# The bias of the residual down projection, written into its PSUM bank by ScalarE instead of added by a TensorE matmul

**Profile.** The page is one execution under the profiler, slowest core; times in us unless marked ns, Lnnn a source line. Parts: engine busy times, 40 slices in busy tenths (PEclk is TensorE's granted clock), DMA queues, the critical chain, the costliest instruction groups (busy, mean ns, idle before and its releaser), DMA issues. The chain is left out here.

```text
span 434.5 us, 8178 instructions
## 1 busy us (share of the span) xinstructions
PE 402.9 (93%) x2365; PEld 321.8 (74%) x2365; DVE 324.6 (75%) x1141; ACT 302.0 (70%) x614; POOL 289.3 (67%) x300
## 2 busy tenths in 40 slices
PE   4699999999999999988999999999999999999950
PEld 3567767777777777765887888888877899999950
DVE  4655777778887777776418999999993688988760
ACT  2467777887777777777657788788776967657620
POOL 3415578887777777775550476666667479999864
PEclk9999999999999999999999999999999999999985
DMA  5645133444111111400023242333111232343201
GB/s 188 248 147 176 48 112 136 141 158 155 64 62 55 55 32 31 127 6 8 8 58 121 81 107 86 90 110 101 54 37 38 82 95 97 111 135 97 87 36 48
DMA packets 26514, 39.42 MB, mean 91 GB/s; under 512 B 4656, under 2 KB 9905, under 8 KB 26470
## 3 DMA queue, kind: packets, MB, share of 16 engines
q1 hardware_dynamic: 21412, 34.35, 24.3%
q0 software_dynamic: 4096, 4.08, 3.2%
q10 hardware_dynamic: 962, 0.47, 0.4%
HBM read 22.10 MB, written 21.23 MB: 100 GB/s over the span
## 5 line engine op out<-in xcount | busy, mean ns | idle before, releaser
L1068 POOL DMA_INDIRECT moe_dram<-e_out,s_in x64 | 66.8, 1044 | 52.4 <-ACT e_out L1017 36.3
L213 POOL DMA_INDIRECT slots_dram<-rows,slot_all x64 | 63.3, 989 | 39.4 <-DVE slot_all L658 24.8
L178 PEld LDWEIGHTS bank<-res_out,h 128*128 128x128 f32 x480 | 62.1, 191 | 5.0 <-ACT h L164 0.3
L178 PE MATMUL bank<-res_out,h 128*128 128x128 f32 x480 | 62.8, 275 | 0.1
L164 ACT ACTIVATE h<-bank,vecs 128x512 f32<-128x512 f32 x64 | 43.1, 684 | 27.8 <-PE bank L159 27.8
L375 PE MATMUL bank<-probT,x_in 128*128 128x512 f32 x128 | 57.8, 593 | 0.8 <-issue 0.8
L512 ACT ACTIVATE prob<-bank,nmax 128x512 f32<-128x512 f32 x64 | 43.9, 688 | 18.1 <-DVE nmax L619 18.1
L1215 POOL TENSOR_SCALAR res<-y,mean,rs 128x128 f32<-128x128 f32 x64 | 54.3, 860 | 2.7 <-issue 2.3
L1006 ACT ACTIVATE h<-bank,vecs 128x512 f32<-128x512 f32 x64 | 43.9, 689 | 14.5 <-PE bank L957 8.3
L619 DVE TENSOR_REDUCE nmax<-bank 128x1 f32<-128x512 f32 x64 | 43.8, 690 | 6.5 <-PE bank L366 6.5
L1109 DVE TENSOR_TENSOR hL<-h,hH 128x512 fp32r<-128x512 f32 x64 | 45.9, 717 | 2.2
(11 more groups left out here) (158 smaller groups left out, 1017.6 us busy)
## 6 DMA issues: line engine op xcount, KB each, us to landing
slots_dram<-empty_t SPq DMA_DIRECT2D x4, 1056.0 KB, 6.6
s_in<-slots_dram SPq DMA_DIRECT2D x16, 264.0 KB, 2.7
xt_in<-x_T SPq DMA_DIRECT2D x16, 256.0 KB, 2.8
x_in<-x_tok SPq DMA_DIRECT2D x16, 256.0 KB, 2.6
moe_dram<-zero_t SPq DMA_DIRECT2D x4, 1024.0 KB
moe<-moe_dram SPq DMA_DIRECT2D x16, 256.0 KB, 2.9
out<-res SPq DMA_DIRECT2D x16, 256.0 KB, 2.0
wi_in<-inter_w SPq DMA_DIRECT2D x8, 256.0 KB, 3.1
```

The lines of the kernel that those rows point to most:

```text
L178: mm = pe.matmul(R, h2[:, u, c, j * P:(j + 1) * P], res_out[:, c], start=False, stop=(c == IC - 1), skip_group_check=True)
L213: po.indirect_dma_start(out=slots_dram, out_offset=bass.IndirectOffsetOnAxis(ap=slot_all[:, b, j:j + 1], axis=0), in_=rows[:, b, j], in_of ...
L1068: po.indirect_dma_start(out=moe_dram, out_offset=bass.IndirectOffsetOnAxis(ap=s_in[:, t % RING, j, D:D + 1].bitcast(U32), axis=0), in_=e_o ...
```

**Old kernel.**

| what | before |
|---|---|
| median of 3 runs (lowest to highest) | 437.84 (436.46 to 438.17) |
| the profiled execution's own time | 436.64 |
| its span in the profile | 434.5 |
| TensorE matmul busy, share of the span | 402.9, 93% |
| VectorE busy | 324.6, 75% |
| ScalarE busy | 302.0, 70% |
| GpSimd busy | 289.3, 67% |

**Computes.**

```python
rh = gelu(attn_out @ res_inter_w + res_inter_b)        # 128 -> 512
res_mlp_out = rh @ res_output_w + res_output_b         # 512 -> 128, bias per column
coef = softmax(attn_out @ res_coef)
out = res_mlp_out * coef[:, :1] + moe_out * coef[:, 1:] + residual
```

**Modification.** The pair and its matmul go. The bias is loaded once, broadcast to all 128 partitions (`bias_rows`, 128x128). ScalarE copies it into the bank (`bias_in`, 128x512, one for each of batches 0 to 14; `last_bias`, 128x128, four for batch 15), and the down projection accumulates upon it: the first of its matmuls waits for `bias_set`. The ScalarE writes stand at fixed places in ScalarE's order of work: those of batches 0 and 1 after the last `o_copy` of attention, that of batch 2 after `res_high` of batch 2, that of batch 3 after the first three `weigh` and `res_high` of batch 5, and those of batches 4 to 14 in the step before their down projection, after the third gelu. The transposes and the output projection that use banks 4 to 7 open and close one accumulation group per bank instead of one per quarter. The diff, cut:

```diff
...
-        ones_pair = sb("ones_pair", [P, P], F32R)
-        bias_pair = sb("bias_pair", [P, J, D], F32R)
+        bias_rows = sb("bias_rows", [P, D])
...
@@ -167,10 +172,7 @@
         def res_down(pe, b, u, k, j):
 
             if j == 0:
-                if not isinstance(b, int) or b >= 4 + KEPT:
-                    pe.wait_ge(y1_ready, J * (b - 3))
-                pe.matmul(psum[4 + k][:], ones_pair[:], bias_pair[:].rearrange("p j d -> p (j d)"),
-                          start=True, stop=False, skip_group_check=True)
+                pe.wait_ge(bias_set, b + 1)
             R = psum[4 + k][:, j * D:(j + 1) * D]
             for c in range(IC):
                 if j == 0:
@@ -183,12 +185,33 @@
         def last_down(pe, b, u, j):
             if j == 0:
                 pe.wait_ge(h2_ready, IC * (b + 1))
+            pe.wait_ge(bias_set, b + j + 1)
             R = psum[j][:, 0:D]
-            pe.matmul(R, ones_pair[:], bias_pair[:, j], start=True, stop=False, skip_group_check=True)
             for c in range(IC):
                 mm = pe.matmul(R, h2[:, u, c, j * P:(j + 1) * P], res_out[:, c], start=False,
                                stop=(c == IC - 1), skip_group_check=True)
             mm.then_inc(last_done, 1)
+
+        def bias_in(act, b, k):
+            if b < KEPT:
+                act.wait_ge(probT_ready, J * NB)
+            elif b == KEPT:
+                act.wait_ge(r1_ready, J * NB)
+            elif b == 3:
+                act.wait_ge(sT_ready, NT)
+            elif b == 4:
+                act.wait_ge(eT_ready, NT)
+            elif b == 5:
+                act.wait_ge(e_ready, NT)
+            else:
+                act.wait_ge(y1_ready, J * (b - 3))
+            act.activation(psum[4 + k][:].rearrange("p (j d) -> p j d", j=J),
+                           bias_rows[:].rearrange("p (a d) -> p a d", a=1).broadcast_to([P, J, D]), ACT.Copy)\
+                .then_inc(bias_set, 1)
+
+        def last_bias(act, j):
+            act.wait_ge(h2_ready, IC * (NB - 1) + j + 1)
+            act.activation(psum[j][:, 0:D], bias_rows[:], ACT.Copy).then_inc(bias_set, 1)
...
-                sp.dma_start(bias_raw[:], res_out_b).then_inc(res_w_loaded, 16)
+                sp.dma_start(bias_rows[:], res_out_b[0:1].broadcast_to([P, D])).then_inc(bias_loaded, 16)
...
                         for k in range(J):
-                            mm = pe.transpose(psum[4 + j % 2][:, k * P:(k + 1) * P],
-                                              prob[:, j, k * P:(k + 1) * P], ident)
+                            mm = pe.matmul(psum[4 + j % 2][:, k * P:(k + 1) * P],
+                                           prob[:, j, k * P:(k + 1) * P], ident, is_transpose=True,
+                                           start=(k == 0), stop=(k == J - 1), skip_group_check=True)
                         mm.then_inc(t_done, 1)
...
                         mm = pe.matmul(psum[6][:, j * D:(j + 1) * D], oT[:, j * P:(j + 1) * P], w_vp[:],
-                                       start=True, stop=True)
+                                       start=(j == 0), stop=(j == J - 1), skip_group_check=True)
...
                 pe.wait_ge(res_loaded, 16)
-                pe.wait_ge(prep_w, 11)
+                pe.wait_ge(prep_w, 3)
...
                 o_copy(NB - 1, 1)
+                act.wait_ge(bias_loaded, 16)
+                bias_in(act, 0, 0)
+                bias_in(act, 1, 1)
                 xnT_copy(NB - 2, 0)
...
                 xnT_copy(NB - 1, 1)
                 res_high(act, 2, 0)
+                bias_in(act, 2, 2)
                 for c in range(IC):
...
                 z_low(0, 0)
-                ve.wait_ge(res_w_loaded, 32)
+                ve.wait_ge(res_w_loaded, 16)
...
-
-                ve.tensor_copy(bias_hi[:], bias_raw[:]).then_inc(prep_w, 1)
-                ve.wait_ge(prep_w, 4)
...
-                ve.tensor_copy(bias_pair[:].rearrange("p j d -> p (j d)"), zero_t[:]).then_inc(prep_w, 1)
-                ve.tensor_copy(ones_pair[:], zero_t[:, 0:P]).then_inc(prep_w, 1)
-                ve.wait_ge(prep_w, 9)
-                ve.tensor_copy(bias_pair[0:2], bias_sum[:].rearrange("p (a d) -> p a d", a=1)
-                               .broadcast_to([2, J, D])).then_inc(prep_w, 1)
-                ve.tensor_copy(ones_pair[0:2], ones_row[:]).then_inc(prep_w, 1)
...
                     for j in range(J):
-                        mm = pe.transpose(psum[7][:, j * P:(j + 1) * P], s_in[:, t % RING, j, 0:D], ident)
+                        mm = pe.matmul(psum[7][:, j * P:(j + 1) * P], s_in[:, t % RING, j, 0:D], ident,
+                                       is_transpose=True, start=(j == 0), stop=(j == J - 1), skip_group_check=True)
...
                     for c in range(IC):
                         if late(b):
                             res_gelu(act, b, u, c)
+                        if b == NB - 1 and c > 0:
+                            last_bias(act, c - 1)
+                        if b == NB and c == 0:
+                            last_bias(act, J - 1)
                         if c == 1:
                             weigh(b - 1, 1 - u)
+                        if c == 2 and b < NB - 1:
+                            bias_in(act, b, k)
                     if late(b + 2):
                         res_high(act, b + 2, u)
...
                 for b in range(EARLY):
                     weigh(b, b % 2)
                 res_high(act, EARLY + 2, EARLY % 2)
+                bias_in(act, EARLY, EARLY % 4)
                 for b in range(EARLY + 1, NB + 1):
...
```

More of the change, by code:

```diff
@@ L127, in build @@
         r_kept = sem("r_kept")
+        probT_ready = sem("probT_ready")
+        r1_ready = sem("r1_ready")
+        sT_ready = sem("sT_ready")
+        eT_ready = sem("eT_ready")
+        bias_loaded = sem("bias_loaded")
+        bias_set = sem("bias_set")
         s_ready = sem("s_ready")
@@ L266, in attention @@
             t_done = sem("t_done")
-            probT_ready = sem("probT_ready")
             pv_done = sem("pv_done")
@@ L271, in attention @@
             rinv_ready = sem("rinv_ready")
-            r1_ready = sem("r1_ready")
             stats_ready = sem("stats_ready")
@@ L907, in experts @@
             woH_ready = sem("woH_ready")
-            sT_ready = sem("sT_ready")
             sH_ready = sem("sH_ready")
@@ L915, in experts @@
             down_done = sem("down_done")
-            eT_ready = sem("eT_ready")
             back_done = sem("back_done")
@@ L973, in back @@
                     for j in range(J):
-                        mm = pe.transpose(psum[5][:, j * P:(j + 1) * P], eT[:, j * P:(j + 1) * P], ident)
+                        mm = pe.matmul(psum[5][:, j * P:(j + 1) * P], eT[:, j * P:(j + 1) * P], ident,
+                                       is_transpose=True, start=(j == 0), stop=(j == J - 1), skip_group_check=True)
                     mm.then_inc(back_done, 1)
@@ L1333, in build @@
             empty_t = place.enter_context(nc.sbuf_tensor("empty_t", [P, J, RW], F32))
[L1334 to L1337, removed]
             a_f = place.enter_context(nc.sbuf_tensor("a_f", [P, D], F32))
```

**After the run.** New time over old: 1.0043, so close to no change.

The changed kernel takes 440.14 us (median of 22 runs, 436.98 to 441.01) against 437.83 us before (22 runs, 436.46 to 439.99). The ratio over all runs is 1.0043, interval 1.0024 to 1.0061: 0.4% slower. (The medians alone differ by 0.5%. The times of both kernels fall into groups: the changed kernel took 436.98 to 437.24 us in 5 of its 22 runs and 439.15 to 441.01 in the other 17.)

A forecast was written before the change was run, and what follows sets the result against it. The prediction took TensorE to bound the kernel (busy 402.9 of 434.5 us), so its order counts. The terms -1.9 - 0.3 - 2.5 + 4.2 + 0.5 sum to 0.0: no change, 437.8 us, range 435.2 to 440.2.

The forecast's parts named there:

- Start, -1.9: Start of attention: without VectorE's eight bias instructions the fourth row maximum ends near 16.0 instead of 17.8; about -1.9 us.
- Batches 0 to 2 and the two early ScalarE writes, -0.3: Batches 0 to 2: dropped bias matmuls give -0.7 us; two early ScalarE writes ahead of the transposed copy take back 0.4.
- Steady work, -2.5 for the bias matmuls of batches 4 to 14: Batches 4 to 14: each bias matmul removed gives back 0.23 us of TensorE's time; -2.5 us.
- 0.5 off the stall: Batch 3's stall of 4.7 us has 0.5 taken back where TensorE waited for a gelu one batch later.
- Batch 3, "it will wait until about 340.7 ... +4.2": Batch 3's down projection, from 336.04, waits until about 340.7 for ScalarE's bias; 4.7 us stall, 0.5 taken back: +4.2.
- End, +0.5: End of the kernel: two of the last bias writes, about 0.3 us each, stand ahead of the last weighting; +0.5.
- The strongest way to slower: Attention's loads or a later wait hold TensorE, losing the start's gain, while batch 3's stall stays whole; ends at 439.9 us.

**Why the prediction was wrong.**

The forecast was no change, 437.8 us with a range of 435.2 to 440.2. The kernel became slower by 0.4% (interval 0.2 to 0.6%), at 440.14 us, 2.3 above the forecast and at the range's upper end. The main cause is TensorE's wait for the bias of batch 3. ScalarE wrote it behind twelve weightings and a rounding, so TensorE stood idle for 4.71 us, and when it went on its clock was granted at 1.2 instead of 2.4 GHz until 346 us, for 5.8 us of its work. With that one write moved ahead in ScalarE's order the kernel took 434.14 us, 0.8% faster than before the change; with the wait kept and TensorE given useless matmuls during it, 437.84 us; and the kernel before with such a wait alone (4.23 us) took 444.49 us, 6.8 more than without.

- **Start, -1.9: right.** The forecast was that TensorE starts earlier when VectorE no longer builds the bias pair ahead of its first row maximum. TensorE's next matmul came 1.82 us earlier, and attention's end 1.95 us earlier. The attention of two executions of the old program ended 0.31 us apart (198.70 and 199.01), so the second figure is good to some 0.3.
- **Batches 0 to 2 and the two early ScalarE writes, -0.3: not refuted, but too small to be read well.** From the last transposes of attention to the first one of the experts it was 28.94 us. In the kernel before with only a wait added much later it was 29.04, at a mean clock of 0.94 from 196 to 226 us in both: 0.10 less. In the profiled execution of before, at full clock, it was 27.50, so a trace at one clock must not be compared there with one at the other.
- **Steady work, -2.5 for the bias matmuls of batches 4 to 14: right.** From batch 5's first up matmul to batch 14's last down matmuls the shift fell from +6.96 to +4.07, by 2.89; 0.47 of this is a wait for a gelu that the kernel before had there (the forecast took 0.5 off the stall for it), and the rest, 2.42, is close to eleven bias matmuls at 0.23.
- **Batch 3, "it will wait until about 340.7 ... +4.2": this step failed.** The length of the wait was right, 4.71 us against 4.7. What it does to TensorE was left out: the wait was counted as lost time only, as if the matmuls after it ran as before. In the trace they went at 0.63 instead of 0.39 us for 128x512, and the shift grew by another 2.80 us, from +4.16 to +6.96, before it shrank. So the step cost about 7.0 us (4.71 less 0.47, and 2.80) where the forecast had 4.2. With the idleness filled and the wait as long as it was, the kernel was 2.3 us faster by the medians and 1.6 by the means, and equal to before within the interval (ratio 1.0012, 0.9986 to 1.0037), which is what the forecast's sum, with no slower clock in it, had said.
- **End, +0.5: right.** The forecast was two bias writes of the last batch ahead of ScalarE's last weighting. They took 0.47 us together, and the last norms moved by another 0.46 us (4.53 less 4.07).
- **The strongest way to slower, a lost gain at the start with the whole stall, at 439.9: not what happened.** The time came out near it, but by another way, which is luck. The first transposes of the experts started at 225.69, against 228.05 in the kernel before with a wait added much later, at the same clock in the gap, so the gain at the start was still there. Nor does 439.9 follow from the forecast's own terms: without the -1.9 they give 439.7, and with the 0.5 not taken off the stall 440.2.

The Trainium skill has the mechanism: "TensorE: Matmul & The Clock Gate", section "What's actually happening", lists 2.4 GHz for a TensorE that was busy and 1.2 GHz for one that was idle, and says that no ratio between these two was measured there. This case's trace agrees: 0.50 of the full clock from 340 to 346 us, 1.00 from 346 to 349. Of the ramp at a kernel's start the same section says that for modelling its penalty is under 1% of a typical kernel's span. The loss in the middle of this kernel has that size too, as 2.8 of 439.0 us is 0.6%, but the forecast's other terms add up to 0.0, so it decided the outcome.

It stays open why 5 of the 22 executions of the changed kernel took only 436.98 to 437.24 us, less than the median of before; no trace was taken of one, so it is not shown that the clock falls after the wait in every execution. The traced executions of before and after differ by 4.14 us, more than the medians (2.31): in the gap before the experts, from 196 to 226 us, the one of before had the full clock and the one of after a mean of 0.94. By the 29.04 and 27.50 us above that is an estimated 1.5 us.

**What to carry to other kernels.**

When work moves from the bound engine to one with time to spare, look up what stands ahead of it in that engine's order at its first use in each stage: the average busy share of 70% did not show a queue of 4.3 us (335.32 to 339.66) at the one place that mattered. A wait of the bound TensorE can cost more than its length, because the matmuls after it may run at half the clock; here 4.7 us cost 7.5 in the trace before anything was given back. Not every wait does that: with the bias write of batch 3 moved ahead, a wait of 1.10 us at the next batch left the clock at 1.00. If a wait can't be removed, giving TensorE something to multiply in it may pay, as 18 useless matmuls did here with 2.3 us by the medians.

**What the runs showed of the hardware.**

- After an idle stretch of 4.71 us TensorE's granted clock was 0.50 from 340 to 346 us, with TensorE busy for 5.8 of them; after 4.36 us of matmuls and 0.52 us idle it was 1.00.
- Shorter waits were followed by a lower clock too: around two of 1.18 and 1.77 us, with eleven small matmuls between them, the mean was 0.72 over the 5 us that take in the second wait. A wait of 1.10 us alone left it at 1.00. In the gap before the experts, with single waits up to 1.7 us, one execution of the old program kept 1.00, and one of the program that is the old one up to there had 0.94.
- ScalarE wrote 128x512 of fp32 into a PSUM bank in 0.58 us. The matmul of the same size that this replaces is recorded with 0.39 us, but the next one starts 0.23 us after it.
